# DLRM tower: 18 of 104 gathers of embedding rows replaced by one-hot products on TensorE, the packing of the sums moved to transfers, and the diagonal spread by ScalarE alone

## The diff under test

Seven tables have 1000 rows; they become fields 0 to 6. Each is loaded whole into SBUF (`small`), 125 partitions with 2 folds of 4 rows. For all seven of them in blocks 0 and 2 and four in block 3, no row is gathered: VectorE compares the ids, broadcast over 125 partitions, with the partition's fold number and gets ones and zeros (`hot`), TensorE multiplies them with the tables (`pick_rows`), which gives four candidate rows a sample, and VectorE masks and adds them (`choose`). `pack` becomes transfers within SBUF on the sync queue for all blocks. The two direct diagonal fields go to ScalarE. VectorE's folding moves into block 1, one `join`, with `place` on ScalarE and both `turn_w12` after `sums(0, 1)`. The layout of the moved rows changes (`MOVES`, `OWN`).

```diff
-def dlrm_tower(nc, ids, tables, w2_in, w1_in, wz_in, top_in, topd_in, dense_in, out):
+
+N_SMALL = 7
+SMALL_ROWS = 1000
+OPTIONS = 4
+FOLDS = 2
+CHOSEN = [range(7), range(0), range(7), range(4)]
+
+
+def dlrm_tower(nc, ids, tables, small_in, picks_in, w2_in, w1_in, wz_in, top_in, topd_in, dense_in, out):
...
-    OWN = [9, 11, 12]
+    OWN = [10, 11, 12]
     N_OWN = len(OWN)
     SHORT = 7
-    MOVES = [(7, 0, 32, N_OWN + 7, ALONE), (7, 32, tri(8), N_OWN + 8, ALONE),
-             (10, 0, 32, N_OWN + 9, ALONE), (10, 32, 64, N_OWN + 10, ALONE), (10, 64, tri(11), N_OWN + 11, ALONE),
-             (8, 0, tri(9), 0, 64)]
-    PACKS = 5
+    FREE = NP + 1
+    MOVES = [(7, 0, 36, N_OWN + 7, FREE), (8, 0, 36, N_OWN + 8, FREE), (8, 36, 45, N_OWN + 9, FREE),
+             (9, 0, 27, N_OWN + 9, FREE + 9), (9, 27, 55, N_OWN + 10, FREE)]
+    MOVED = 16 * (1 + len(MOVES))
+    ASIDE = 16 * (QUARTERS + 1)
     PER_CHUNK = N_OWN + HALF
...
     NCUT = len(CUTS) - 1
-    DIRECT = range(CUTS[-1], NF)
     LAG = 6
+
+
+    SP = SMALL_ROWS // (FOLDS * OPTIONS)
+    CHOICES = [len(fields) for fields in CHOSEN]
+    CHOICE_AT = [sum(CHOICES[:b]) for b in range(BLOCKS)]
+    N_CHOICES = sum(CHOICES)
+    HOT_BLOCKS = [b for b in range(BLOCKS) if CHOICES[b]]
+    assert SP * FOLDS * OPTIONS == SMALL_ROWS
+
+    def gathers(b, f):
+        return len([n for n in range(b % 2, b + 1, 2) if f not in CHOSEN[n]])
+
+    def done_before(b):
+        return len([n for n in HOT_BLOCKS if n < b])
 
...
         idx = sb("idx", [P, BLOCKS, NF], I32)
+        small = sb("small", [SP, N_SMALL, FOLDS, OPTIONS * K])
+        place_of = sb("place_of", [P, FOLDS], I32)
+        option = sb("option", [P, BLOCKS, N_SMALL], I32)
+        mask = sb("mask", [P, BLOCKS, N_SMALL, OPTIONS])
...
         w12 = sb("w12", [P, N_SLOTS, P])
+
+        hot_room = w12[0:SP, 0:FOLDS * (CHOICES[0] + CHOICES[2]), :].rearrange("p (c h) n -> p c h n", h=FOLDS)
+        hot = {0: hot_room[:, 0:CHOICES[0], :, :], 2: hot_room[:, CHOICES[0]:, :, :],
+               3: wz_nat[0:SP, :, :].rearrange("p a b -> p (a b)")[:, 0:CHOICES[3] * FOLDS * P].rearrange(
+                   "p (c h n) -> p c h n", h=FOLDS, n=P)}
         w12t = sb("w12t", [P, N_SLOTS, P])
         own_w = sb("own_w", [P, HALF, NP])
...
-        def pack(engine, copy, b, c):
+        def pack(queue, b, c):
             own_l, cross_l = HALF * c, HALF * (1 - c)
-            engine.wait_ge(s_T, NG * b + GROUPS * (c + 1))
+            queue.wait_ge(s_T, NG * b + GROUPS * (c + 1))
             if c == 1:
                 alone = T[1][ALONE:ALONE + HALF, HALF:NF, :]
                 for q in range(QUARTERS):
-                    copy(across[q * ROWS:q * ROWS + HALF, :, :], alone[:, q * N_CROSS:(q + 1) * N_CROSS, :])
-                copy(T[0][ALONE:ALONE + HALF, NF, :], alone[:, HALF - 1, :]).then_inc(s_packed, 1)
-            copy(T[c][ALONE:ALONE + tri(SHORT), cross_l:cross_l + SHORT, :],
-                 T[c][0:tri(SHORT), own_l:own_l + SHORT, :]).then_inc(s_packed, 1)
-            if c == 1:
-                engine.wait_ge(s_packed, PACKS * b + 3)
+                    queue.dma_start(across[q * ROWS:q * ROWS + HALF, :, :],
+                                    alone[:, q * N_CROSS:(q + 1) * N_CROSS, :]).then_inc(s_aside, 16)
+                queue.dma_start(T[0][ALONE:ALONE + HALF, NF, :], alone[:, HALF - 1, :]).then_inc(s_aside, 16)
+            queue.dma_start(T[c][FREE:FREE + tri(SHORT), cross_l:cross_l + SHORT, :],
+                            T[c][0:tri(SHORT), own_l:own_l + SHORT, :]).then_inc(s_moved[c], 16)
             for l, first, end, slot, row in MOVES:
-                last = copy(T[c][row:row + end - first, l_of(c, slot), :], T[c][first:end, own_l + l, :])
-            last.then_inc(s_packed, 1)
+                queue.dma_start(T[c][row:row + end - first, l_of(c, slot), :],
+                                T[c][first:end, own_l + l, :]).then_inc(s_moved[c], 16)
 
         @block.sync
         def _(sp):
             sp.dma_start(idx[:, 0, :], ids[:, 0:NF]).then_inc(s_ids0, 16)
             sp.wait_ge(s_ids0, 16)
-            for n in range(0, len(W2_CHUNKS), 2):
-                load_w2(sp, n)
+            sp.dma_start(picks[:, 0:CHOICES[0], :].rearrange("p c n -> p (c n)"),
+                         picks_in[:, 0:CHOICES[0] * P].to_broadcast([SP, CHOICES[0] * P])).then_inc(s_picks0, 16)
+            load_w2(sp, 0)
+            load_w2(sp, 2)
+            sp.dma_start(small[:, :, :, :].rearrange("p f h r -> p (f h r)"), small_in).then_inc(s_small, 16)
+            load_w2(sp, 4)
+            sp.dma_start(picks[:, CHOICES[0]:, :].rearrange("p c n -> p (c n)"),
+                         picks_in[:, CHOICES[0] * P:].to_broadcast([SP, (N_CHOICES - CHOICES[0]) * P])
+                         ).then_inc(s_picks, 16)
+            load_w2(sp, 6)
             sp.dma_start(idx[:, 1:BLOCKS, :], ids[:, NF:BLOCKS * NF].rearrange("p (b f) -> p b f", f=NF)
                          ).then_inc(s_ids, 16)
             sp.dma_start(wz_nat[:, :, :], wz_in).then_inc(s_wz, 16)
             sp.dma_start(denseT[:, :], dense_in).then_inc(s_dense, 16)
             sp.dma_start(topd[:, :], topd_in).then_inc(s_dense, 16)
             sp.dma_start(top[:, :], top_in).then_inc(s_top, 16)
-            for b in range(BLOCKS):
+            def send(b):
                 sp.wait_ge(s_y, b + 1)
                 sp.dma_start(out[b * P:(b + 1) * P, :].rearrange("p o -> o p"), y[:, :]).then_inc(s_out, 16)
+
+            for b in range(BLOCKS):
+                pack(sp, b, 0)
+                if b > 0:
+                    send(b - 1)
+                pack(sp, b, 1)
+            send(BLOCKS - 1)
...
             nc.gpsimd.affine_select(out=ident[:, :], in_=ident[:, :], compare_op=ALU.not_equal, fill=1.0, base=0,
                                     pattern=[[-1, P]], channel_multiplier=1).then_inc(s_ident, 1)
+            nc.gpsimd.iota(place_of[:, :], pattern=[[1, FOLDS]], base=0, channel_multiplier=FOLDS
+                           ).then_inc(s_place_of, 1)
             pool.wait_ge(s_ids0, 16)
             for b in range(BLOCKS):
+                if b == 1:
+                    pool.wait_ge(s_ids, 16)
+                if b >= 2:
+                    pool.wait_ge(s_turned, NF * (b - 1))
                 for f in range(NF):
-                    if b == 1 and f == 0:
-                        pool.wait_ge(s_ids, 16)
-                    if b >= 2 and f == 0:
-                        pool.wait_ge(s_diag, b - 1)
+                    if f in CHOSEN[b]:
+                        continue
                     nc.gpsimd.indirect_dma_start(emb[b % 2][:, f, :], None, tables[f],
...
+            def place(c):
+                act.wait_ge(s_own, c + 1)
+                act.wait_ge(s_set, 2)
+                slots = slice(slot_of(c, N_OWN), slot_of(c, N_OWN + SHORT))
+                nc.scalar.copy(w12t[:, slots, FREE:FREE + tri(SHORT)], own_w[:, 0:SHORT, 0:tri(SHORT)])
+                for l, p0, p1, slot, row in MOVES:
+                    nc.scalar.copy(w12t[:, slot_of(c, slot), row:row + p1 - p0], own_w[:, l, p0:p1])
+                for s, l in enumerate(OWN):
+                    last = nc.scalar.copy(w12t[:, slot_of(c, s), 0:tri(l + 1)], own_w[:, l, 0:tri(l + 1)])
+                last.then_inc(s_placed, 1)
+
...
-                    pack(act, nc.scalar.copy, 0, 0)
+                    place(0)
                 else:
                     keep_y(b - 1)
                 keep_T(b, 1)
                 if b == 0:
                     act.wait_ge(s_top, 16)
                     nc.scalar.mul(kb2[:, :], b2, float(K)).then_inc(s_kb2, 1)
+                    keep_w12(0)
+                    place(1)
                     keep_w12(1)
-                    pack(act, nc.scalar.copy, 0, 1)
                     act.wait_ge(s_kb2, 1)
                 if b + 1 < BLOCKS:
                     spread(b + 1, 0)
...
                 return nc.vector.memset(spare[:, n:n + 1], 0.0)
 
+            def weigh_options(blocks):
+                blocks = slice(blocks[0], blocks[-1] + 1)
+                nc.vector.tensor_scalar(option[:, blocks, :], idx[:, blocks, 0:N_SMALL], OPTIONS - 1, None,
+                                        ALU.bitwise_and).then_inc(s_option, 1)
+                dve.wait_ge(s_option, 1 if blocks.start == 0 else 2)
+                for o in range(OPTIONS):
+                    last = nc.vector.tensor_scalar(mask[:, blocks, :, o], option[:, blocks, :], float(o), None,
+                                                   ALU.is_equal)
+                last.then_inc(s_mask, 1)
+
+            def find_rows(first, end):
+
+                nc.vector.tensor_scalar(picks[:, first:end, :], picks[:, first:end, :], 2, None,
+                                        ALU.arith_shift_right).then_inc(s_shift, 1)
+                dve.wait_ge(s_shift, 1 if first == 0 else 2)
+                dve.wait_ge(s_place_of, 1)
+
+            def heat(b):
```

(201 more changed lines are left out.)

## The computation

```python
# ids (512, 26); 26 tables with 1000 (seven of them), 1250, 12500 or 125000 rows of 32 floats
e = jnp.stack([tbl_f[ids[:, f]] for f in range(26)], axis=1)            # (512, 26, 32)
def _cin_layer(x_prev, x0, W, b):
    return jnp.einsum('bik,bjk,hij->bhk', x_prev, x0, W) + b[None, :, None]
x1 = _cin_layer(e, e, W1, b1)                                          # 128 outputs
x2 = _cin_layer(x1, e, W2, b2)                                         # 128 outputs
z = jnp.sum(jnp.concatenate([x1, x2], axis=1), axis=-1)                # (512, 256)
h = jnp.concatenate([z, dense_ctx], axis=1)                            # + 16 dense features
h = jnp.maximum(h @ W_top1 + b_top1, 0.0)                              # 512
h = jnp.maximum(h @ W_top2 + b_top2, 0.0)                              # 256
return h @ W_top3
```

## Baseline

| | us |
|---|---|
| time, median of 3 runs | 171.74 (169.98 to 171.96) |
| the profiled execution: time | 172.11 |
| the profiled execution: span | 170.3 |
| busy: PE / DVE / ACT / POOL | 136.1 / 98.2 / 102.3 / 104.8 |
| granted TensorE clock, mean | 0.91 |

### Profiler output for the unedited kernel

The page is one execution under the profiler, slowest core; times in us unless marked ns, Lnnn a source line. Parts: engine busy times, 40 slices in busy tenths (PEclk is TensorE's granted clock), DMA queues, the critical chain, the costliest instruction groups (busy, mean ns, idle before and its releaser), DMA issues.

```text
span 170.3 us, 3041 instructions
## 1 busy us (share of the span) xinstructions
PE 136.1 (80%) x1068; PEld 124.1 (73%) x1068; DVE 98.2 (58%) x515; ACT 102.3 (60%) x200; POOL 104.8 (62%) x110
## 2 busy tenths in 40 slices
PE   0299980004998979999999997699979399999995
PEld 0156640004987969998999996699979299999993
DVE  5125799899799615471199935625996463216100
ACT  0977778521479899848668566376381656662022
POOL 4778787777777777777777777777777740000000
PEclk9999998555699985899999999999999759999999
DMA  2996100001110110001111110100010100000000
GB/s 16 361 369 204 18 12 12 12 15 15 18 12 12 15 16 14 14 13 15 15 12 15 13 14 12 15 15 14 15 15 12 14 12 4 0 0 4 0 0 0
DMA packets 5115, 5.80 MB, mean 34 GB/s; under 512 B 2118, under 2 KB 3914, under 8 KB 4972
## 3 DMA queue, kind: packets, MB, share of 16 engines
q0 software_dynamic: 3328, 1.71, 7.3%
q1 hardware_dynamic: 1196, 2.75, 5.0%
q10 hardware_dynamic: 576, 1.15, 1.8%
HBM read 5.60 MB, written 0.00 MB: 33 GB/s over the span
## 4 chain that ended last, share of the span: by engine, by line
POOL 56%; PE 19%; issue 18%; DMA 2%; ACT 2%; POOLq 1%; DVE 0%
POOL emb L236 56%; PE ring L577 7%; PE z_ps L594 4%; PE z_ps L644 3%; PE h_ps L635 3%; DMA emb<-in_tbl,idx 1%; ACT diag L260 1%; DMA idx<-in_ids 1%; POOLq L83 1%; PE h_ps L626 1%; PE z_ps L652 1%; PE z_ps L611 0%; ACT h L296 0%; ACT z L285 0%; ACT y L303 0%
## 5 line engine op out<-in xcount | busy, mean ns | idle before, releaser
L236 POOL DMA_INDIRECT emb<-in_tbl,idx x104 | 104.1, 1001 | 32.8 <-issue 31.4
L577 PE MATMUL ring<-diag,pairs 128*96 128x108 f32 (+1 forms) x512 | 52.6, 266 | 19.3 <-DVE diag L369 15.6
L577 PEld LDWEIGHTS ring<-diag,pairs 128*96 128x96 f32 (+1 forms) x512 | 51.2, 176 | 21.0 <-issue 19.5
L360 DVE STREAM_TRANSPOSE embT<-emb 128x32 f32<-128x32 f32 x104 | 24.6, 238 | 39.8 <-DMA emb<-in_tbl,idx 39.5
L277 ACT COPY room_t<-ring 96x432 f32<-96x432 f32 (+1 forms) x64 | 32.6, 518 | 22.2 <-PE ring L577 22.2
L260 ACT COPY diag<-embT 32x416 f32<-32x416 f32 (+2 forms) x48 | 31.5, 657 | 14.0 <-DVE embT L360 13.5
L377 DVE TENSOR_TENSOR pairs<-embT 128x32 f32<-128x32 f32 (+12 forms) x104 | 37.0, 372 | 2.9 <-PE ring L577 2.6
L594 PE MATMUL z_ps<-room_t,w 124*128 124x128 f32 (+7 forms) x256 | 33.7, 294 | 0.1
L594 PEld LDWEIGHTS z_ps<-room_t,w 124*128 124x128 f32 (+7 forms) x256 | 32.4, 208 | 0.8 <-DVE room_t L203 0.3
L567 PE MATMUL ring<-w1f,room_t 128*128 128x352 f32 x52 | 17.6, 503 | 7.5 <-DVE w1f L517 7.5
L567 PEld LDWEIGHTS ring<-w1f,room_t 128*128 128x128 f32 x52 | 10.9, 211 | 13.7 <-DVE w1f L517 7.5
(11 more groups left out here) (53 smaller groups left out, 87.1 us busy)
## 6 DMA issues: line engine op xcount, KB each, us to landing
emb<-in_tbl,idx POOLq DMA_INDIRECT x104, 2.4
top<-in_top SPq DMA_DIRECT2D x1, 1026.5 KB, 12.2
room_t<-in_w SPq DMA_DIRECT2D x3, 256.0 KB, 5.0
room_t<-in_w ACTq DMA_DIRECT2D x3, 256.0 KB, 6.3
wz_nat<-in_wz SPq DMA_DIRECT2D x1, 640.0 KB, 7.9
w_nat<-in_w ACTq DMA_DIRECT2D x1, 352.0 KB, 4.3
room_t<-in_w SPq DMA_DIRECT2D x1, 128.0 KB
out_y<-y SPq DMA_DIRECT2D x4, 0.5 KB
```

Of the source, the lines that this page charges most:

```text
L236: nc.gpsimd.indirect_dma_start(emb[b % 2][:, f, :], None, tables[f], bass.IndirectOffsetOnAxis(ap=idx[:, b, f:f + 1], axis=0)).then_inc(s_ ...
L360: nc.vector.transpose(embT[b % 2][:, :, f], emb[b % 2][:, f, :]).then_inc(s_turned, 1)
L577: last = nc.tensor.matmul(ring[n % RING][0:ROWS_OF[c], i * WIDE:(i + 1) * WIDE], pairs[c][:, r, :], diag[:, r, :, :], start=True, stop=True)
```

## Forecast, written ahead of the run

It took GpSimd's gathers and TensorE to bound the kernel, and TensorE alone after the change. 66 + 17 + 2 x 26.6 + 2 + 29.1 = 167 us of span, about 1.4 us more as time: predicted 168.0 us, range 161 to 175.

## On the chip

Change in run time: +13.3%.

The changed kernel takes 193.5 us (median of 4 runs, 193.2 to 195.28) against 171.56 us before (the three runs above and a fourth): a ratio of 1.133, 95% interval 1.124 to 1.141. The span of the profiled execution is 193.5 us against 170.3. That execution took 195.28 us, 1.8 us more than the median, so the spans differ by 23.2 us where the medians differ by 21.9.

The account below looks back on a forecast made before the run.

Parts of the forecast that it names:

- The gathers end near 114 us and no longer bind: GpSimd: dropping 18 of 104 gathers at 1.3 us each saves 23 us, so they end near 114 instead of 138 us.
- The 9.4 us that this was to take off blocks 1 and 2: TensorE, blocks 1 and 2: fewer gathers take off 2.6 and 6.8 us, leaving 26.6 us of work in each.
- The F products end near 30 us, the first sums start near 38: Start of block 0: F products end near 30 instead of 25.1 us, first sums start at about 38 instead of 40.65.
- the added TensorE work: TensorE: 36 more products at 0.25 us each, 3.5 us amid the F products, 3.5 after block 0's sums, 2 later.
- ScalarE's 31.5 us over 104 fields: Diagonal before block 0's first sums: 0.3 us a field, 8 us after the F copies.
- The packing costs nothing on the path: Blocks' packing transfers: the forecast's sum holds no term for them; their late landing appears only as the strongest way to slower.
- The rival in the forecast: Packing transfers land late, 3 us of wait in each of four blocks, about 180 us; slower by over 2% had chance 0.15.
- The dense layer starts near 66 us: Block 0's dense layer, behind VectorE's folding and block 1's own work to 64 us: starts near 66 instead of 61.65 us.
- The estimate of the folding: VectorE: first folding 9 us from 34 us on, placed by ScalarE at about 49 us; the second takes 11 us.
- What is left of the sum: After the dense layer's start: 17 us rest of block 0, 2 x 26.6, 2 for products, 29.1 from block 3 on.

## Looking back

### Why the prediction was wrong

The forecast was 168.0 us, 2% faster than before; the kernel takes 193.5 us, 13% slower. Two mechanisms of nearly equal size make the loss, and both were shown by taking them away. The transfers of the ids and of the small tables, 2 MB that are new, have 125 rows, and what queued behind them ran on about 5 of the 16 DMA engines (a share of 0.33 at 130 GB/s, where 128 rows gave all 16 at 409 GB/s); with 128 rows the kernel took 183.5 us, 10.0 less. The packing transfers are issued one by one on one queue behind each block's last sums; with the packing done by ScalarE and VectorE again it took 183.7 us, 9.8 less. With both repaired it took 171.8 us, the time of before.

Point by point:

- **The gathers end near 114 us and no longer bind.** About right: the last one is issued at 117 us, and TensorE waits for none. The 9.4 us that this was to take off blocks 1 and 2 were nearly there: with both repairs these blocks take 6.5 us less, 56.2 instead of 62.6, with 2.0 us of added products among them, so 8.5 us.
- **The F products end near 30 us, the first sums start near 38.** This is the first step that failed. I priced the added TensorE work, 3.5 us (5.0 us measured, partly at half clock behind a wait; 3.3 with 128 rows), and not the 2 MB of new transfers in front of it. The F products began at 13.6 instead of 7.5 us, waited 3.1 us for the small tables and ended at 38.9 us. VectorE waited 15.2 us for the ids of blocks 2 and 3, which stand in its program ahead of the choice for block 0, though block 0 does not need them, and the last fields came to the diagonal late: first sums at 51.3 us. With 128 rows the two numbers were 30.1 and 39.5 us, close to the forecast. The loads also held up the queue that issues them: issuing the last six took 1.7 to 5.1 us each, where the same six with 128 rows took 0.2 to 2.3. How much a mere reordering on VectorE would save was not tried. A slip beside it: the forecast spread ScalarE's 31.5 us over 104 fields, but before the change VectorE did two of every 26, so it was 0.33 us a field and 8.5 us, not 8; with 128 rows it took 8.5.
- **The packing costs nothing on the path.** This is the second step that failed, by leaving the term out of the sum. Each transfer keeps its queue busy for about 0.75 us and lands 1.9 us after its issue begins; eleven of them are in place 9.8 us after the first is issued (141.90 to 151.67 in block 2), and TensorE wants them 2.2 us earlier. TensorE waits 1.9 us in block 1 and 3.0 to 3.4 us in each of blocks 2 and 3. Behind the waits in blocks 1 and 3 its mean granted clock is 0.61 and 0.68, and products that took 2.7 us at full clock took 4.3 and 3.9. With three of the eleven transfers issued by ScalarE's queue instead, in the kernel with 128 rows, the time went from 183.5 to 174.4 us: it is the issue on one queue that costs. The rival in the forecast, 3 us of wait from late packing in each of four blocks, was of the right kind and nearly of the right size (three blocks, 9.8 us with the slower products), but it stood at 180 us because the late start was not in it.
- **The dense layer starts near 66 us.** The estimate of the folding was sound: 67.1 us with both repairs, 78.0 us in the kernel as changed, the late start being the difference. Next to the 61.65 us of before it is a third loss, 5.4 us: 3.3 us are products for block 2 and 3.7 us a wait for the folding, less the 1.3 us by which the first sums start earlier. (Unrounded these come to 5.6; small changes in the work between make the difference.) It eats what the gathers gave, which is why the repaired kernel only draws level.
- **What is left of the sum.** With both repairs its terms measure 67.1 + 17.6 + 56.2 + 29.1 = 170 us of span, where the forecast had 167, and time minus span is 1.8 us and not 1.4. So the rest of the working holds to 3 us, and it was the two terms above that put the result outside. The forecast of 168.0 is also 0.4 us under its own sum, 167 and 1.4.

That the folding behind block 0 alone makes up the rest was read from the timelines and not tried by itself. The kernel without the one-hot part at all, with 104 gathers, took 187.8 us in one run: its dense layer started at 71.1 us, its block 3 at 152.7 us, and the gathers, all issued by 140 us, did not bind. That the whole diagonal is now ScalarE's was not undone by itself either: TensorE waits 0.8 us for it at the start of each of blocks 1 to 3, and before the change 0.3 us at the start of block 1. And no kernel had both repairs and all the gathers, so what dropping them is worth there was not measured.

### What to carry to other kernels

Count every new transfer like work on an engine: its bytes, the number of rows that it is split by, and the time that its issue holds the queue. Pad a tile of 125 rows to 128 before it is loaded in a stage that waits for loads, and spread a group of small transfers over queues (putting first those that are wanted first is advice that no run here tried). And before a producer off TensorE is shortened, see whether something else will be late by then: here a folding moved behind block 0 spent all that the dropped gathers gave.

### What the runs showed of the hardware

- Behind transfers of 125 rows from DRAM a third of the DMA engines had a backlog that ran at 130 GB/s; with 128 rows all of them ran, at 409 GB/s. Transfers of 128 rows queued behind those of 125 were held up as well: one of 640 KB landed 20.8 us after its issue, 11.3 us when the same three had 128 rows, and 7.9 us in the kernel before, which lacks them. Single issues on the sync queue took up to 5.1 us in that stage.
- A small transfer inside SBUF held its queue 0.70 to 0.78 us in block 2 (up to 1.2 in the other blocks), whether it moved 4.5 or 98 KB, and landed 1.9 us after its issue began. A queue of ScalarE beside the sync queue was as quick, 0.77 us for one and 1.50 for two, and slowed the other by at most 0.13 us over four.
- Reading one DRAM row into all 128 partitions did not keep the DMA engines from 409 GB/s: a broadcast of 704 KB, in flight in that window, landed 11.0 us after its issue; a plain load of 896 KB, issued 1.3 us before it, landed 9.8 us after its own.
- TensorE's granted clock behind a wait differed from case to case. After 3.1 us without work (for the small tables) it was 0.50, the 1.2 GHz level, from 24 to 27 us. After 1.9 us in block 1 it was 0.50 for the next 3 us, and after 2.1 us in block 3 it stayed at 1.00, the 2.4 GHz level, for 1 us and then fell to 0.50. After 2.2 us in block 2 it stayed at 1.00. In the kernel before it was 0.50 from 135 to 138 us, behind the 2.9 us of wait in block 2 that the gathers caused.
